# Queries of the second half of the rows in attention tiles 0 and 1, in place of 1 and 2

## The edit

The two groups of queries of tile 1 are computed at the end of tile 0, and those of tile 2 at the end of tile 1. In tile 0 ScalarE takes the exponentials of group 2 of tile 1 ahead of the evacuation of the queries instead of behind it. The scores' waits for the lower parts of the queries come one tile earlier: tile 2 now waits for 6 of them, where it waited for 4, and tile 3 for all 8, where it waited for 6.

```diff
-        Q_AT = {1: (0, 1), 2: (2, 3)}
+        Q_AT = {0: (0, 1), 1: (2, 3)}
...
                 if more:
                     exponentials(t + 1, 0, 2)
+                if t == 0:
+                    exponentials(t + 1, 2, 1)
                 for g in Q_AT.get(t, ()):
                     evacuate_q(1, g, g % 2)
                 if last:
                     evacuate_xq(1)
                 if t == 0:
                     evacuate_o(t)
-                if more:
+                if more and t > 0:
                     exponentials(t + 1, 2, 1)
...
                 at_least(pe, biased, 2 * (t - 1) + hf + 1)
-                pe.wait_ge(q_lo_ready, 2 * G if half else 2 * hf + 2 if t == 0 else G if t < 3 else G + 2)
+                pe.wait_ge(q_lo_ready, 2 * hf + 2 if t == 0 else G if t == 1 else G + 2 if t == 2 else 2 * G)
```

## What the kernel has to compute

```python
def _L0_xattn_ref(q, k, v, attn_bias, wq_w, wk_w, wv_w, proj_w, proj_b):
    qp = (q @ wq_w.T).reshape(B, N, H, D) * scale
    kp = (k @ wk_w.T).reshape(B, -1, H, D)
    vp = (v @ wv_w.T).reshape(B, -1, H, D)
    attn = jnp.einsum('bnhd,bmhd->bhnm', qp, kp) + attn_bias
    attn = jax.nn.softmax(attn, axis=-1)
    x = jnp.einsum('bhnm,bmhd->bnhd', attn, vp).reshape(B, N, C)
    return x @ proj_w.T + proj_b

def lowprec_linear(x, w, b, m_bits, bk):        # block_quant: steps of 2^(floor(log2(amax)) - 3)
    xq = block_quant(x, m_bits, bk)
    wq = block_quant(w, m_bits, bk)
    return jnp.einsum('bsk,nk->bsn', xq, wq) + b

# _L0_ffn_ref(x): lowprec_linear(gelu(lowprec_linear(x, w_fc, b_fc)), w_proj, b_proj)
x = x + _L0_xattn_ref(_layernorm(x, axis=-1), ctx_1024, ctx_1024, fside_Bx16xSxS2_0, ...)
x = x + _L0_ffn_ref(_layernorm(x, axis=-1), ...)
```

## Baseline

| | |
|---|---|
| time, median of 3 runs | 212.35 us (211.83 to 212.69) |
| the profiled execution | 211.22 us |
| its span, slowest core | 209.7 us (cores 206.9 to 209.7) |
| TensorE (PE) busy | 184.8 us, 88% |
| VectorE (DVE) busy | 160.8 us, 77% |
| GpSimd (POOL) busy | 137.2 us, 65% |
| ScalarE (ACT) busy | 97.6 us, 47% |
| chain that ended last, by engine | PE 37%, DVE 22%, POOL 18%, issue 15% |

### One profiled run, no edit

One profiled execution on the slowest core, in us unless ns is written; L12 is line 12 of the kernel. 1 busy time (PEld: TensorE's weight loads), 2 busy tenths in 40 slices (PEclk: granted clock), 3 DMA queues, 4 the chain that ended last, 5 costly groups with the idle time before them and its releaser, 6 DMA issues.

```text
span 209.7 us, 3939 instructions; the slowest of 8 cores (206.9 to 209.7 us)
## 1 busy us (share of the span) xinstructions
PE 184.8 (88%) x1032; PEld 129.8 (62%) x1032; DVE 160.8 (77%) x273; ACT 97.6 (47%) x244; POOL 137.2 (65%) x148
## 2 busy tenths in 40 slices
PE   5379999986799997999999679992999999999993
PEld 5369857876787976988888446760343343444451
DVE  2598377798952999989999948698888888887841
ACT  0062523796643816668677458243235254152130
POOL 2397104699969249999999917437498687656330
PEclk9855599997999999999999969998599999999999
DMA  6899998149599975998983210022223242372721
GB/s 131 250 323 330 317 278 256 31 137 264 153 178 281 213 170 110 201 230 266 216 176 52 68 36 2 0 52 50 55 50 77 60 113 53 100 139 63 153 83 67
DMA packets 42375, 30.30 MB, mean 145 GB/s; under 512 B 33535, under 2 KB 34675, under 8 KB 42355
## 3 DMA queue, kind: packets, MB, share of 16 engines
q1 hardware_dynamic: 42163, 29.98, 58.9%
q0 software_dynamic: 192, 0.08, 0.2%
HBM read 19.91 MB, written 2.12 MB: 105 GB/s over the span
## 4 chain that ended last, share of the span: by engine, by line
PE 37%; DVE 22%; POOL 18%; issue 15%; DMA 3%; ACT 2%; DVEq 1%; SPq 1%; POOLq 0%; ACTq 0%
POOL hid L389 9%; PE psum L1017 7%; PE psum L992 5%; POOL hq L392 4%; PE psum L1033 3%; PE psum L904 3%; PE psum L907 3%; DVE psum L752 3%; PE psum L911 3%; DMA x_all<-x 3%; DVE hid L769 2%; POOL hq L467 2%; DVE ham L752 2%; PE psum L894 2%; PE psum L1041 2%
## 5 line engine op out<-in xcount | busy, mean ns | idle before, releaser
L467 POOL TENSOR_TENSOR hq<-hid,hmag 128x512 bf16<-128x512 f32 x24 | 24.6, 1047 | 20.7 <-DVE hid L769 20.7
L389 POOL TENSOR_TENSOR hid<-hid,hmag 128x1024 f32<-128x1024 f32 x16 | 30.6, 1915 | 10.2 <-DVE hmag L710 10.2
L500 ACT ACTIVATE prob<-prob,nmx 128x77 f32<-128x77 f32 x128 | 34.2, 350 | 2.1 <-DVE nmx L670 2.1
L530 ACT ACTIVATE psum<-psum 128x512 f32<-128x512 f32 x32 | 18.6, 584 | 32.0 <-PE psum L992 32.0
L992 PE MATMUL psum<-wfc_t,xn 128*128 128x512 bf16 x128 | 33.1, 405 | 0.0
L392 POOL TENSOR_TENSOR hq<-hid,hmag 128x1024 bf16<-128x1024 f32 x16 | 30.7, 1918 | 2.3
L1017 PE MATMUL psum<-wpj_t,prob 128*128 128x512 bf16 x128 | 29.1, 379 | 0.0
L947 PE MATMUL psum<-pairs 124*128 124x66 f32 (+1 forms) x160 | 20.7, 271 | 1.1 <-DVE xn_lo L638 0.8
L992 PEld LDWEIGHTS psum<-wfc_t,xn 128*128 128x128 bf16 x128 | 12.3, 103 | 15.2 <-issue 5.0
L1017 PEld LDWEIGHTS psum<-wpj_t,prob 128*128 128x128 bf16 x128 | 12.5, 98 | 14.8
L947 PEld LDWEIGHTS psum<-pairs 124*128 124x128 f32 x160 | 19.4, 191 | 2.2 <-issue 2.0
(11 more groups left out here) (113 smaller groups left out, 367.1 us busy)
## 6 DMA issues: line engine op xcount, KB each, us to landing
bias_in<-bias SPq DMA_DIRECT2D x8, 616.0 KB, 6.2
hid<-w_fc SPq DMA_DIRECT2D x8, 512.0 KB, 9.6
hid<-w_proj SPq DMA_DIRECT2D x8, 512.0 KB, 5.5
x_all<-x SPq DMA_DIRECT2D x8, 256.0 KB, 7.9
out<-x_all SPq DMA_DIRECT2D x8, 256.0 KB, 2.3
wfc_t<-wk SPq DMA_DIRECT2D x1, 1024.0 KB, 8.9
wpj_t<-wq SPq DMA_DIRECT2D x2, 512.0 KB, 10.6
wfc_t<-wv SPq DMA_DIRECT2D x1, 1024.0 KB, 12.0
```

What stands on the lines that cost most here:

```text
L389: nc.gpsimd.tensor_tensor(w, w, magic, ALU.add).then_inc(wchunk_sum, 1)
L467: nc.gpsimd.tensor_tensor(by_block(hq[:, t % 2, part], XB), by_block(hid_slot[t % 3][:, part], XB), spread(hmag[:, t % 2, k * XB:(k + 1) * ...
L500: last = nc.scalar.activation(part, part, ACT.Exp, bias=nmx[:, t % 2, h:h + 1])
L530: nc.scalar.activation(u_bank(t, k), u_bank(t, k), ACT.Gelu).then_inc(gelu_ready, 1)
```

## On the chip

New time over old: 1.023, so slower.

The changed kernel takes 216.98 us (median, 216.60 to 217.22) against 212.52 us (211.83 to 212.85) for the kernel before: ratio 1.023, 95% interval 1.0188 to 1.0272, or 4.46 us by the medians. The ratio goes by the runs in the faster of two states of the chip alone, so it is not the quotient of these medians (1.021). The interval lies above 1: the kernel became slower, by about 2%. The profiled execution took 216.93 us.

The account below looks back on a forecast made before the run. The prediction took GpSimd as the limit from 75.96 us, with TensorE and VectorE passing on tile 0's delay before that. It added 4.3 us to 212.35 us for 216.6 us, range 214.9 to 217.9.

Parts of the forecast that it names:

- The path: Tile 0's queries delay tile 2's scores and bias sum, then VectorE's chunk 3 maxima and GpSimd's start, by 4.3 us.
- The size: Tile 2's scores begin 4.84 us later, about 1.0 comes back: 3.8 to 4.8 us, about 4.3.
- term for the clock: From tile 2's scores to its bias sum, TensorE staying at full clock wins back about 1.0 of 2.07 us.
- What tile 2 saves: Work saved in tile 2 on TensorE, ScalarE and VectorE falls into the stretch that GpSimd limits: worth nothing.
- counter-case: Last stretch: a granted clock of 1.0 instead of 0.94 returns up to 5.2 us, giving 211.5 us; faster had 0.04.

## Review

### Why the prediction was right

The main cause: beside attention, VectorE takes the block maxima of the feed-forward weights, chunk by chunk, and GpSimd waits for them. The move puts four query groups, in place of two, ahead of the maxima of chunk 3, which GpSimd waits for last before a stretch in which it works without a break. GpSimd starts that chunk 4.33 us later (80.29 us instead of 75.96), and the kernel takes 4.46 us more (216.98 us against 212.52).

- The path. The prediction held that the delay goes from tile 0's queries through the scores and the bias sum of tile 2 to VectorE's maxima and so to GpSimd. The traces show it at each mark: the bias sum of tile 2 is 4.46 us late, GpSimd's chunk 2 4.34 us (66.13 against 61.79), chunk 3 4.33 us. From chunk 3 on GpSimd has no wait up to its step that lets TensorE begin the feed-forward stage, and the changed kernel's chain of waits runs through it. An intervention bears this out: with the queries left where the change puts them and VectorE's maxima of chunk 3 moved ahead of tile 1's queries, the kernel took 209.55 us, 7.4 less, although attention's tile 3 came no earlier. Behind tile 3 attention gained there too, so the chain, not this run, shows that GpSimd is the limit to the end of that stretch.
- The size. The prediction priced tile 0's queries, from the end of the tile's products with the values to the last lower part of the queries (which VectorE writes), by the same sequence in tile 1, 7.14 us; it measured 7.14. The score matmuls before the bias sum were to win about 1.0 us back, if TensorE kept its clock: from the scores' start to the bias sum it took 1.28 us instead of 2.07, so 0.8 us. On the slowest core of the kernel before, the stretch from 49 to 59 us was granted 0.83 of the clock, behind a wait of TensorE of 1.57 us; in the changed kernel, with the queries in that gap, 49 to 63.5 us had 1.00. The sum for the delay of the bias sum was 4.3 us; 4.46 were measured, 4.19 of them since the products' end (that the time grew by 4.46 us too is a coincidence). Of this, about 1.1 us is the wait for the lower parts, as tile 0's queries share banks with tile 2's first scores: in other banks the way from chunk 1 to chunk 3 on GpSimd was 26.66 us instead of 27.72.
- What comes back depends on the core. On cores 0, 1 and 4 of the kernel before TensorE had the same wait of 1.57 us, and yet 49 to 59 us was granted 1.00; so that wait alone does not explain the lower clock. From chunk 1 to chunk 3 these three took 22.5 us, the other five 23.7 to 24.1, and in the changed kernel all eight take 27.7. The move thus costs 5.2 us on the three and 3.6 to 4.0 on the others, among them the four slowest, which set the time. The prediction's term for the clock came true because its rows were those of the slowest core.
- What tile 2 saves. The prediction gave it no worth, as GpSimd limits that stretch. It held: from the start of chunk 3 to GpSimd's first step for the feed-forward inputs it took 44.62 us, and 44.50 before, though TensorE was busy 3.89 us less in it.
- Both halves of the move. Moving only tile 2's groups to tile 1 cost 6.1 us (217.77 against 211.68 on that chip), with GpSimd's wait ahead of chunk 3 grown from 6.25 to 11.87 us. Moving only tile 1's groups to tile 0 cost 2.0 us, not the gain of some 1.4 expected: chunk 3 did start 1.44 us earlier, but tile 2 then lost it to a late load, late lower parts, and a new wait of 2.29 us ahead of chunk 5.
- What the prediction left out. That GpSimd has no idle time behind chunk 3 to absorb a delay held. A gain there would have been another matter: in the kernel before, VectorE's constants for chunk 5 were ready at 91.95 + 0.19 = 92.14 us, only 0.7 us before GpSimd began that chunk at 92.87. With nothing else moved, no more than that would have been kept; this is read from the rows and not tested by itself.
- The counter-case, a better clock in the last stretch that would return up to 5.2 us, didn't happen: it was granted 0.94 before and 0.95 after.

With GpSimd fed one chunk a tile, the same move made the kernel faster, 215.03 us against 221.13: with the queries left in tile 2, GpSimd waited 5.16 us more, ahead of chunk 5. So the sign is not a matter of tile 0 alone. But there TensorE also stood idle in tile 0 for 6.63 us without the move and 4.58 with it, so that the sign hangs on GpSimd's last wait is argued, not shown by that pair.

### What to carry to other kernels

Find the last wait of the engine that then works without a break, here by the idle time on GpSimd's rows: work moved ahead of what ends that wait costs its full length less the gaps that it fills, and work taken from behind it is worth nothing while that engine stays the limit. Price a moved sequence by the same sequence elsewhere in the trace, at the clock that the slowest core was granted, up to the step that releases the next one, not by its matmuls alone. Before counting on a gain at that wait, look how long ahead of time the next one is met; here it was 0.7 us.

### What the runs showed of the hardware

VectorE's smallest steps can become long ones beside GpSimd. The two constants of a weight chunk (128x64) take 0.20 us each where GpSimd is idle. In the kernel before, those of chunk 4 took 0.78 and 1.70 us, beside GpSimd's work on chunk 3. In the kernel before with chunks 2 and 3 a tile earlier, those of chunk 2 met GpSimd at work (start, us, engine, line):

```profile
54.38 1.22 DVE L701 TENSOR_REDUCE ham<-hid 128x32 f32<-128x1024 f32 x1 [1.44 <-DMA hid<-w_fc]
55.61 1.91 POOL L389 TENSOR_TENSOR hid<-hid,hmag 128x1024 f32<-128x1024 f32 x1
55.70 1.88 DVE L707 TENSOR_SCALAR ham<-ham 128x64 int32<-128x64 int32 x1
57.67 1.91 POOL L392 TENSOR_TENSOR hq<-hid,hmag 128x1024 bf16<-128x1024 f32 x1
57.75 1.88 DVE L711 TENSOR_SCALAR hmag<-ham 128x64 f32<-128x64 f32 x1 [0.17 <-DVE ham L707]
59.55 0.68 DVE L689 TENSOR_TENSOR o_lo<-psum,o_hi 128x512 fp32r<-128x512 f32 x1
```

Each took 1.88 us and ended within 0.1 us of GpSimd's instruction, so the pair held up all that stood behind it on VectorE, from the lower part of o on, by 3.4 us; the profile counts it as busy time, not as a wait. For that lower part TensorE stood idle 6.63 us. The maxima at 54.38, beside GpSimd too, took 1.22 us, near their 1.21 elsewhere. The Trainium skill, in "SBUF — State Buffer", section "SBUF: two separate sides", describes a port pair that VectorE's 2-port modes and GpSimd's instructions lock for a whole instruction, the other being blocked: the trace agrees, with 1.88 us against 0.20. That these steps ran in such a mode, no run here shows.
